# Gates and expert biases as one row, a selection matrix by one copy, a total moved from ScalarE to VectorE

## The chip, the cores and the metric

The kernel runs on the 8 cores of one Trainium2 chip. Each core has its own 4 batches of the input and a full copy of all weights; the cores don't talk to each other. The time is that of the slowest core, in microseconds (us) of the device. A core has five engines that run side by side and wait for each other through semaphores: TensorE (PE, with its weight loads as PEld), VectorE (DVE), ScalarE (ACT), GpSimd (POOL) and SyncE (SP). SP, ACT and POOL issue DMA transfers; each of the three has a queue of its own (in the profile q1 is SP's, q10 ACT's, q0 POOL's), and all run on the core's 16 DMA engines.

## What is computed

```python
# x: 32 batches of 128 tokens x 256; ctx_1024 the same shape; 8 cores, 4 batches each
x = x + jnp.tanh(g_xattn[0]) * align(ctx_1024, layernorm(x))
x = x + jnp.tanh(g_ffn[0])   * moe(layernorm(x))

def align(small, large):                 # per batch
    D = sqrt(max(aa + bb - 2 a @ b.T, 0))            # 128 x 128 distances
    R = dtw_cost(D)                                  # D[i,j] + min(up, left, diagonal)
    path = backtrack(R)                              # from (127,127) to (0,0)
    return zeros.at[j].add(small[i])                 # along the path

def moe(X):
    shared = silu(X @ sW1 + sb1) @ sW2 + sb2
    logits = einsum('btd,ed->bte', X, routing_W) + expert_bias
    act = sqrt(softplus(logits));  top 2 of 8 experts keep their act as weight
    return shared + sum over experts of weight * (silu(X @ rW1[e] + rb1[e]) @ rW2[e] + rb2[e])
```

`g_xattn` and `g_ffn` are one number each, `expert_bias` is 8 numbers.

## The kernel before

A core works through stages that follow each other, with the preparation of the next ones put beside them.

**Distances (0 to about 19 us).** SP issues the loads of x and of the context batch by batch, then the weights (`w1f`, `w2f`). ACT issues the load of the first context batch and, between its own computations, ten small loads (`small_loads`, lines 573 to 586), the last three of which are the expert biases and the two gates, each one spread over 128 partitions by the transfer. All ten, and SP's two loads of `w2f`, count on one semaphore, `w_in`. VectorE takes mean and variance of each batch (`stats`), GpSimd makes 1/sqrt of them (`root_of`), VectorE normalises, TensorE turns tokens and context, ACT or VectorE take them out of PSUM. VectorE also makes a reversed copy of each turned batch (`reverse`, L1167), and the token norms (L1159); TensorE needs all four norms (L845), and the reversed copy of its batch, for the products (L864). VectorE turns each batch's product to squared distances (`guard`, L1176), ACT takes the roots in three groups (batch 0; batches 1 and 2; batch 3; `roots`, L523) into `Dst`.

**Spreading the distances.** Eight transfers from SBUF to SBUF (`send`, L312) move `Dst` into `Dall`, where a row of the dynamic program lies across partitions: four by SP (batches 0 and 1), three by GpSimd (batch 2 and half of 3), one by ACT. GpSimd's queue holds before them the constants that it makes, among them `sel3`: a 24 x 8 x 128 matrix with a one where the partition, modulo 8, is the expert's number. TensorE uses it only near the end (`gate_rows`), to spread the experts' weights.

**Dynamic program (70 rows).** VectorE waits for all eight transfers (in front of the first L1293) and then makes one row after the other. Then it walks the path back (L1355, 63 steps), two tables ahead. Beside these ACT and TensorE scale and split the weights and form the products with tokens and context that the last stage needs.

**Experts.** Masks from the path, second normalisation, routing, and 9 experts (8 and the shared one); the output leaves in two transfers.

All scales of the 16-bit parts come from sums of squares. The context's and tokens' sum is 4 numbers in PSUM (`pCsum`); ACT adds them up (`squares_total`, L540), and GpSimd goes on from `ctot` after its three transfers (L409). The order of the work is fixed by hand: each engine's instructions run in the order in which its block of the code has them.

Of the kernel before, what the change touches and what calls it, by code (L numbers as in the profile page):

```python
# [5 lines left out]
ALU = mybir.AluOpType  # L6
ACT = mybir.ActivationFunctionType
# [6 lines left out]
P = 128  # L14
# [14 lines left out]
def build_kernel(nc, x, ctx_in, g_xattn, g_ffn, routing_W, expert_bias, sW1, sb1, sW2, sb2,  # L29
# [23 lines left out]
    with ctx:  # L53
# [38 lines left out]
        ebias = sb("ebias", [P, E])  # L92
        gates = sb("gates", [P, 2])
        gtanh = sb("gtanh", [P, 2])
# [12 lines left out]
        outg = sb("outg", [P, 2])  # L107
        ctot = sb("ctot", [P, 1])
        wjunk = sb("wjunk", [P, NE])
        wpart = sb("wpart", [P, 2, 4])  # L110
# [20 lines left out]
        rank = sb("rank", [P, B, E])  # L131
        sel3 = sb("sel3", [3 * E, E, P], BF16)
        spreadM = sb("spreadM", [P, 2, QB, P], F16)

# [77 lines left out]

        lane_c, consts, dall_init = sem("lane_c"), sem("consts"), sem("dall_init")
        x_in = [sem(f"x_in{b}") for b in range(B)]
# [132 lines left out]
        def _(pool):  # L347
# [21 lines left out]
            for b in range(B):  # L369
# [6 lines left out]

            nc.gpsimd.memset(sel3[:, :, :], 0.0).then_inc(lane_c, 1)
            nc.gpsimd.memset(half[:, :], 0.5).then_inc(consts, 1)
# [5 lines left out]
                           allow_small_or_imprecise_dtypes=True).then_inc(lane_c, 1)  # L384
            pool.wait_ge(lane_c, 4)
            nc.gpsimd.memset(iotaL[:, 0:1], BIG).then_inc(consts, 1)
            for k in range(3):
                pool.wait_ge(lane_c, 4 + k)
                nc.gpsimd.affine_select(out=sel3[:, :, :], in_=sel3[:, :, :], compare_op=ALU.not_equal, fill=1.0,
                                        base=-E * k, pattern=[[-1, E], [0, P]],  # L390
                                        channel_multiplier=1).then_inc(lane_c if k < 2 else consts, 1)

# [103 lines left out]
        def _(act):  # L496
# [40 lines left out]

            def squares_total():
                act.wait_ge(csum_ps, 1)
                nc.scalar.activation(wjunk[:, 0:B], pCsum, ACT.Copy, accum_out=ctot[:, :]).then_inc(csum_r, 1)  # L540

            def centred(b):
# [31 lines left out]
            def small_loads(b):  # L574
                if b == 0:
                    act.dma_start(b1row[0:E, :], rb1).then_inc(w_in, 16)
                    act.dma_start(b1row[E:NE, :], sb1.rearrange("(a h) -> a h", a=1)).then_inc(w_in, 16)
                    act.dma_start(b2[0:E, :], rb2).then_inc(w_in, 16)
                elif b == 1:
                    act.dma_start(b2[E:NE, :], sb2.rearrange("(a h) -> a h", a=1)).then_inc(w_in, 16)  # L580
                    act.dma_start(rw[:, :], routing_W).then_inc(w_in, 16)
                elif b == 2:
                    act.dma_start(ebias[:, :], expert_bias.rearrange("(a e) -> a e", a=1).to_broadcast([P, E])).then_inc(w_in, 16)
                    act.dma_start(gates[:, 0:1], g_xattn.rearrange("(a e) -> a e", a=1).to_broadcast([P, 1])).then_inc(w_in, 16)
                else:
                    act.dma_start(gates[:, 1:2], g_ffn.rearrange("(a e) -> a e", a=1).to_broadcast([P, 1])).then_inc(w_in, 16)

# [11 lines left out]
            send(act, 3, 1, dall[2])  # L599
            squares_total()  # L600
            nc.scalar.preload_act_table_set("silu_and_others")
# [22 lines left out]
            def gate_tanh():  # L624
                act.wait_ge(w_in, 16 * W_LOADS)
                nc.scalar.activation(gtanh[:, :], gates[:, :], ACT.Tanh).then_inc(gt_r, 1)

# [9 lines left out]
            def turned_weights():  # L637
                act.wait_ge(prep_T, 1)
                nc.scalar.copy(rwF[:, :, :], pPrep[:, 0:KT * E].rearrange("p (k e) -> p k e", e=E)).then_inc(rwF_r, 1)
                nc.scalar.copy(b1[:, :], pPrep[:, 32:32 + NE]).then_inc(rwF_r, 1)  # L640

            def small_squares():
                act.wait_ge(rwF_r, 2)
                nc.scalar.activation(wjunk[:, :], b1[:, :], ACT.Square, accum_out=wpart[:, 0, 3:4]).then_inc(wsum_r, 1)
                act.wait_ge(wsum_r, 3)
                nc.scalar.activation(wjunk[:, 0:E], ebias[:, :], ACT.Square, accum_out=wsum[:, 4:5]).then_inc(wsum_r, 1)
                act.wait_ge(wsum_r, 4)
# [172 lines left out]
        def _(pe):  # L820
# [140 lines left out]
            for k in range(KT):  # L961
                nc.tensor.transpose(pPrep[:, E * k:E * k + E], rw[:, P * k:P * k + P], ident[0:E, 0:E])
            nc.tensor.transpose(pPrep[:, 32:32 + NE], b1row[:, :], ident[0:NE, 0:NE]).then_inc(prep_T, 1)
            fill(0)
# [150 lines left out]
            second(0, range(0, B // 2))  # L1115
            pe.wait_ge(consts, 10)
            pe.wait_ge(cfT_r, 1)
# [16 lines left out]
        def _(dve):  # L1134
# [79 lines left out]

            dve.wait_ge(consts, 5)
            for h, lane in ((0, 0), (1, SIDE)):
                for n, value in enumerate((1.0, 4.0)):
                    nc.vector.tensor_scalar(lanes14[:, h, n, :], ident[:, lane::QUAD], value, None, ALU.mult).then_inc(lanes14_r, 1)
# [295 lines left out]
```

## Time and profile before

| | before |
|---|---|
| time, median of 3 runs | 134.54 us (134.54, 134.54, 135.98) |
| the profiled execution, own time | 135.92 us |
| its span (slowest core, first to last instruction) | 134.1 us |
| spans of the 8 cores | 129.0 to 134.1 us |
| VectorE busy in the slowest core | 105.4 us (79%) |
| TensorE | 97.9 us (73%) |
| ScalarE | 92.6 us (69%) |
| GpSimd | 64.8 us (48%) |

The shares are over the whole span. The cores run the same program on data of the same size, but each has a trace of its own; a core's row is taken from the trace of that core. All times in rows are microseconds from the start of the core's span.

### The profile page before, as it was taken

Reading aid. Unit: us, or ns where it says so; the run is one execution under the profiler, and the core shown is the slowest. Engines: PE = TensorE matmul, PEld = TensorE weight load, DVE = VectorE, ACT = ScalarE, POOL = GpSimd, SP = SyncE. Lnnn points to the kernel's source line nnn. Section 1 sums busy time; section 2 is a strip of 40 time slices with the busy share of each in tenths; the row PEclk is TensorE's granted clock in tenths of the full one; section 3 lists DMA queues with packets and bytes.
Section 4 is the critical chain, followed back from the end, with each engine's and each line's share of the span. In section 5 each row is a group of like instructions: output and inputs, shape, how many; then the busy total and the mean of one; then the engine's idle time right before and its main releaser. Section 6 shows DMA issues by size and latency. Waiting matters only on the chain. (4 is left out here: it accounts for less than half of the span.)

```text
span 134.1 us, 2853 instructions; the slowest of 8 cores (129.0 to 134.1 us)
## 1 busy us (share of the span) xinstructions
PE 97.9 (73%) x769; PEld 71.0 (53%) x769; DVE 105.4 (79%) x734; ACT 92.6 (69%) x232; POOL 64.8 (48%) x108
## 2 busy tenths in 40 slices
PE   3997800119874374689759998998199998999980
PEld 3797800119433152547446654455088996686760
DVE  5479497099999999999998999999846499886230
ACT  3425773757889988787679999976945295977300
POOL 7459769110871000000005999999954143484620
PEclk9999985556999955559995999999955999999999
DMA  3785484100000000000000000000000000000005
GB/s 97 188 228 159 118 242 67 23 2 0 0 2 0 0 2 0 0 7 0 0 2 5 2 0 0 0 2 8 0 5 0 0 5 0 0 0 5 0 0 156
DMA packets 6775, 4.45 MB, mean 33 GB/s; under 512 B 1658, under 2 KB 6736, under 8 KB 6760
## 3 DMA queue, kind: packets, MB, share of 16 engines
q1 hardware_dynamic: 5808, 3.97, 10.7%
q10 hardware_dynamic: 760, 0.19, 0.8%
q0 software_dynamic: 192, 0.11, 0.7%
q8 instruction: 6, 0.10, 0.3%
q14 instruction: 9, 0.07, 0.3%
HBM read 3.44 MB, written 0.52 MB: 30 GB/s over the span
## 5 line engine op out<-in xcount | busy, mean ns | idle before, releaser
L1355 DVE SCALAR_TENSOR_TENSOR junk<-bank,VZ,table 128x128 f32<-128x128 f32 x63 | 22.1, 351 | 2.4
L402 POOL TENSOR_TENSOR b2rest<-b,b2part 9x256 f32<-9x256 f32 x1 | 0.7, 658 | 31.1 <-ACT b2part L676 31.1
L1293 DVE TENSOR_TENSOR arena<-arena 128x32 f32<-128x32 f32 x70 | 12.3, 175 | 4.2 <-DMA Dall<-Dst 4.2
L1299 DVE TENSOR_TENSOR_SCAN arena<-arena,Dall 128x33 f32<-128x33 f32 x70 | 15.3, 218 | 0.0
L402 POOL TENSOR_TENSOR Dall<-xnT,Dall 128x512 f16<-128x512 f32 x9 | 10.4, 1158 | 8.5 <-ACT Dall L802 6.5
L611 ACT ACTIVATE run_add<-LF 128x64 f16<-128x64 f16 x35 | 9.0, 256 | 6.2 <-DVE LF L1260 6.0
L1081 PE MATMUL bank<-w,Dall 128*128 128x256 f16 x108 | 13.0, 273 | 0.3 <-issue 0.3
L955 PE MATMUL bank<-RL,spreadM 128*128 128x128 f16 x64 | 10.9, 249 | 3.0 <-DVE RL L1269 3.0
L402 POOL TENSOR_TENSOR made<-xn,made 128x384 f16<-128x384 f32 x13 | 11.6, 905 | 0.1
L1081 PEld LDWEIGHTS bank<-w,Dall 128*128 128x128 f16 x108 | 10.0, 98 | 2.7 <-issue 1.3
L567 ACT CAST made<-bank 128x384 f16<-128x384 f32 x24 | 11.4, 474 | 0.0
L956 PE MATMUL bank<-RL,spreadM 128*128 128x128 f16 x64 | 10.9, 249 | 0.0
L620 ACT ACTIVATE table<-bank 128x512 f16<-128x512 f32 (+1 forms) x17 | 9.6, 570 | 1.0 <-PE bank L956 1.0
L1302 DVE STREAM_SHUFFLE arena<-arena 128x1 f32<-128x1 f32 x68 | 10.2, 150 | 0.0
L1269 DVE TENSOR_TENSOR_SCAN RL<-run_add,run_min 128x66 f16<-128x66 f16 x35 | 10.0, 284 | 0.1
L955 PEld LDWEIGHTS bank<-RL,spreadM 128*128 128x128 f16 x64 | 6.9, 110 | 5.3 <-DVE RL L1269 5.1
L1056 PE MATMUL bank<-identh,made 128*128 128x128 f16 x72 | 9.2, 232 | 0.0
L898 PE MATMUL bank<-w,xTs 128*128 128x384 f16 x24 | 8.9, 372 | 0.3 <-ACT w L572 0.3
L1056 PE MATMUL bank<-mask,made 128*128 128x128 f16 x72 | 9.2, 231 | 0.0
L898 PE MATMUL bank<-w,cTs 128*128 128x384 f16 x24 | 7.9, 330 | 1.3 <-ACT xn L552 0.8
L899 PE MATMUL bank<-w,xTs 128*128 128x384 f16 x24 | 8.8, 368 | 0.0
L900 PE MATMUL bank<-w,xTs 128*128 128x384 f16 x24 | 8.6, 360 | 0.0
(299 smaller groups left out, 330.7 us busy)
## 6 DMA issues: line engine op xcount, KB each, us to landing
w1f<-L_ffn_rW SPq DMA_DIRECT2D x2, 512.0 KB, 7.7
w2f<-L_ffn_rW SPq DMA_DIRECT2D x1, 1024.0 KB
xt<-x SPq DMA_DIRECT2D x4, 128.0 KB, 4.2
out<-sq SPq DMA_DIRECT2D x2, 256.0 KB, 2.8
ct<-ctx SPq DMA_DIRECT2D x3, 128.0 KB, 4.6
Dall<-Dst SPq DMA_DIRECT2D x4, 35.0 KB
ct<-ctx ACTq DMA_DIRECT2D x1, 128.0 KB, 3.7
w1f<-L_ffn_sW SPq DMA_DIRECT2D x1, 128.0 KB, 5.2
```

The source lines that it names most:

```text
L402: return nc.gpsimd.tensor_tensor(o, whole, high, ALU.subtract)
L567: nc.scalar.copy(item_half(n, 0), item_bank(n)).then_inc(high_r, 1)
L898: nc.tensor.matmul(o, lhsT(0, i), rhs(0, i), start=(i == 0), stop=False)
L955: nc.tensor.matmul(pTab[g % 3][:, q, :], spreadM[:, 0, q, :], RL[:, rows, 0:W], start=True, stop=False)
L956: mm = nc.tensor.matmul(pTab[g % 3][:, q, :], spreadM[:, 1, q, :], RL[:, rows, 1:W + 1], start=False, stop=True)
L1056: mm = nc.tensor.matmul(o, made[:, kind, part, k, e, :], rhs, start=(kind == 0 and part == 0), stop=(kind == 1 and part == 1))
L1081: mm = nc.tensor.matmul(pY[k], halves[:, s % 3, a, S * k:S * k + S], w2[:, b, (s - 1) % NE, :], start=(s == 0 and k % 2 == 0 and (a, b) == ...
L1269: nc.vector.tensor_tensor_scan(RL[:, rows, :].rearrange("p t w -> p (t w)"), run_add[:, rows, :].rearrange("p t w -> p (t w)"), run_min[:, ...
L1293: nc.vector.tensor_tensor(M[:, t, 1:W + 1], R[:, t, 1:W + 1], R[:, t, 0:W], ALU.min).then_inc(mrow, 1)
L1299: nc.vector.tensor_tensor_scan(R[:, t + 1, :], M[:, t, :], Dall[:, :, t], BIG, ALU.min, ALU.add).then_inc(costs, 1)
L1302: nc.vector.stream_shuffle(M[:, t + 1, 0:1], R[:, t, W:W + 1], shift[1]).then_inc(mrow, 1)
L1355: nc.vector.scalar_tensor_tensor(out=junk[:, :], in0=far_iota, scalar=VH[:, i + 1:i + 2], in1=table[:, i, :], op0=ALU.is_le, op1=ALU.mult, ...
```

## The change

The three broadcasting loads become three loads into one row of 10 numbers on one partition. TensorE multiplies a column of ones with that row and so puts the 10 numbers on all partitions in PSUM; tanh reads the gates there, and ACT copies the expert biases to SBUF. `sel3` is made from three 24 x 8 pieces of the identity matrix, added by two small additions, and one copy that repeats each number 128 times, instead of a memset and three selects over the whole matrix. The sum of the 4 numbers `pCsum` is taken by VectorE, ahead of its constants, instead of by ACT behind its transfer.

```diff
-            nc.gpsimd.memset(sel3[:, :, :], 0.0).then_inc(lane_c, 1)
+            parts3 = slice(0, 3 * E)
+            nc.gpsimd.tensor_tensor(third[:, :], ident[parts3, 0:E], ident[parts3, E:2 * E], ALU.add).then_inc(sel_r, 1)
+            pool.wait_ge(sel_r, 1)
+            nc.gpsimd.tensor_tensor(third[:, :], third[:, :], ident[parts3, 2 * E:3 * E], ALU.add).then_inc(sel_r, 1)
+            pool.wait_ge(sel_r, 2)
+            nc.gpsimd.tensor_copy(sel3[:, :, :], third[:, :].unsqueeze(2).to_broadcast([3 * E, E, P])).then_inc(sel_r, 1)
...
-            for k in range(3):
-                pool.wait_ge(lane_c, 4 + k)
-                nc.gpsimd.affine_select(out=sel3[:, :, :], in_=sel3[:, :, :], compare_op=ALU.not_equal, fill=1.0,
-                                        base=-E * k, pattern=[[-1, E], [0, P]],
-                                        channel_multiplier=1).then_inc(lane_c if k < 2 else consts, 1)
...
-            def squares_total():
-                act.wait_ge(csum_ps, 1)
-                nc.scalar.activation(wjunk[:, 0:B], pCsum, ACT.Copy, accum_out=ctot[:, :]).then_inc(csum_r, 1)
...
-                    act.dma_start(ebias[:, :], expert_bias.rearrange("(a e) -> a e", a=1).to_broadcast([P, E])).then_inc(w_in, 16)
-                    act.dma_start(gates[:, 0:1], g_xattn.rearrange("(a e) -> a e", a=1).to_broadcast([P, 1])).then_inc(w_in, 16)
+                    act.dma_start(one_row[:, 0:E], expert_bias.rearrange("(a e) -> a e", a=1)).then_inc(w_in, 16)
+                    act.dma_start(one_row[:, E:E + 1], g_xattn.rearrange("(a e) -> a e", a=1)).then_inc(w_in, 16)
...
-                    act.dma_start(gates[:, 1:2], g_ffn.rearrange("(a e) -> a e", a=1).to_broadcast([P, 1])).then_inc(w_in, 16)
+                    act.dma_start(one_row[:, E + 1:E + 2], g_ffn.rearrange("(a e) -> a e", a=1)).then_inc(w_in, 16)
...
-                act.wait_ge(w_in, 16 * W_LOADS)
-                nc.scalar.activation(gtanh[:, :], gates[:, :], ACT.Tanh).then_inc(gt_r, 1)
+                act.wait_ge(prep_T, 1)
+                nc.scalar.activation(gtanh[:, :], pPrep[:, 48 + E:48 + E + 2], ACT.Tanh).then_inc(gt_r, 1)
...
+                nc.scalar.copy(ebias[:, :], pPrep[:, 48:48 + E]).then_inc(eb_r, 1)
...
-            nc.tensor.transpose(pPrep[:, 32:32 + NE], b1row[:, :], ident[0:NE, 0:NE]).then_inc(prep_T, 1)
+            nc.tensor.transpose(pPrep[:, 32:32 + NE], b1row[:, :], ident[0:NE, 0:NE])
+            nc.tensor.matmul(pPrep[:, 48:48 + E + 2], ones[0:1, :], one_row[:, :], start=True, stop=True).then_inc(prep_T, 1)
...
+            dve.wait_ge(csum_ps, 1)
+            nc.vector.tensor_scalar(vsum[:, :], pCsum, 1.0, 0.0, ALU.mult, ALU.add, accum_out=ctot[:, :]).then_inc(csum_r, 1)
```

On GpSimd, between the constants and the three transfers `Dall<-Dst`, the instructions stood like this before (`sel` is `sel3`, sizes are partitions x elements):

```order
L374 TENSOR_SCALAR cen<-ident 128x128
L375 MEMSET cen 128x128
L377 MEMSET sel 24x1024
L378 MEMSET half 128x32
L379 IOTA iotaS 128x128
L381 IOTA rank 128x32
L383 IOTA iotaL 128x128
L386 MEMSET iotaL 128x1
L389 AFFINE_SELECT sel<-sel 24x1024 x3
L312 DMA Dall<-Dst 4x32x70 x3
```

The same place on GpSimd with the change:

```order
L376 TENSOR_SCALAR cen<-ident 128x128
L377 MEMSET cen 128x128
L380 TENSOR_TENSOR third<-ident 24x8
L382 TENSOR_TENSOR third<-third,ident 24x8
L384 CAST sel<-third 24x1024
L385 MEMSET half 128x32
L386 IOTA iotaS 128x128
L388 IOTA rank 128x32
L390 IOTA iotaL 128x128
L393 MEMSET iotaL 128x1
L314 DMA Dall<-Dst 4x32x70 x3
```

Two small additions and one copy of 1024 elements stand where the memset stood, and nothing is left between the last constant and the transfers.

On ACT, in the distances stage, the small loads stand between the context's squares (`sq`) and copies (`cT`); before:

```order
L503 ACTIVATE sq,csq<-ct 128x256
L508 COPY cT<-bank 128x256
L583 DMA ebias<-L_ffn_expert_bias 128x8
L584 DMA gates<-g_xattn 128x1
L503 ACTIVATE sq,csq<-ct 128x256
L508 COPY cT<-bank 128x256
L586 DMA gates<-g_ffn 128x1
```

With the change:

```order
L505 ACTIVATE sq,csq<-ct 128x256
L510 COPY cT<-bank 128x256
L581 DMA one_row<-L_ffn_expert_bias 1x8
L582 DMA one_row<-g_xattn 1x1
L505 ACTIVATE sq,csq<-ct 128x256
L510 COPY cT<-bank 128x256
L584 DMA one_row<-g_ffn 1x1
```

The three loads keep their places in the queue; what they write shrinks from 128 partitions to one.

## Rows read from the trace of the kernel before

**Rows 1.** Spans and granted clock of three of the cores

```profile
core 0: 134.1 us, clock 0.860
core 1: 133.9 us, clock 0.844
core 3: 130.7 us, clock 0.856
```

**Rows 2.** Timelines of VectorE, first row L1293, on cores 0, 1, 3, 4: start, us, what

```profile
26.98 0.19 DVE L1293 TENSOR_TENSOR arena<-arena 128x32 f32<-128x32 f32 x1 [4.18 <-DMA Dall<-Dst]
27.68 0.19 DVE L1293 TENSOR_TENSOR arena<-arena 128x32 f32<-128x32 f32 x1 [6.19 <-DMA Dall<-Dst]
25.23 0.19 DVE L1293 TENSOR_TENSOR arena<-arena 128x32 f32<-128x32 f32 x1 [2.13 <-DMA Dall<-Dst]
23.86 0.19 DVE L1293 TENSOR_TENSOR arena<-arena 128x32 f32<-128x32 f32 x1 [2.65 <-DMA Dall<-Dst]
```

**Rows 3.** Timelines of ACT's queue, its transfer of `Dst`, cores 1, 3, 4

```profile
17.13 0.66 ACTq L312 DMA_DIRECT2D Dall<-Dst  x1
18.92 0.65 ACTq L312 DMA_DIRECT2D Dall<-Dst  x1
17.01 0.66 ACTq L312 DMA_DIRECT2D Dall<-Dst  x1
```

**Rows 4.** Timelines of SP's queue, cores 1 and 4

```profile
8.99 0.43 SPq L327 DMA_DIRECT2D w2f<-L_ffn_rW  x1
13.89 8.11 SPq L312 DMA_DIRECT2D Dall<-Dst  x4
...
13.63 3.13 SPq L312 DMA_DIRECT2D Dall<-Dst  x4
```

**Rows 5.** Timelines of TensorE at the wait for `w_in`, cores 1 and 4

```profile
24.09 0.37 PE L962 MATMUL bank<-ident,rw 8*128 8x8 f32 x2 [9.15 <-DMA w2f<-L_ffn_rW]
19.07 0.38 PE L962 MATMUL bank<-ident,rw 8*128 8x8 f32 x2 [4.24 <-DMA gates<-g_ffn]
```

**Rows 6.** Stretches, core 1 then core 4; last columns: DMA engines' busy share, GB/s

```profile
9.00:11.00 2.00, 2.00 (x20) 2.00 (x20) 1.79 (x9) 1.73 (x8) 1.92 (x5) 1.00 1.01 255
11.00:12.00 1.00, 1.00 (x12) 1.00 (x11) 1.00 (x3) 0.16 (x1) 1.00 (x5) 1.00 0.20 46
13.00:14.00 1.00, 1.00 (x11) 1.00 (x11) 0.47 (x2) 0.77 (x4) 0.86 (x2) 1.00 0.12 23
...
12.00:13.00 1.00, 1.00 (x11) 1.00 (x11) 0.61 (x3) 0.72 (x3) 1.00 (x2) 1.00 0.22 48
```

**Rows 7.** DMA view, core 1, 11 to 14 us: queue, packets, MB, share of 16 engines

```profile
q1 hardware_dynamic: 169, 0.08, 13.5%
q10 hardware_dynamic: 147, 0.00, 2.3%
```

**Rows 8.** Timelines: VectorE core 0; VectorE and ACT core 1

```profile
10.55 1.50 DVE L1167 COPY xnT<-xnT 128x256 f32<-128x256 f32 x1
...
10.11 0.40 DVE L1167 COPY xnT<-xnT 128x256 f32<-128x256 f32 x1
10.57 1.44 DVE L1167 COPY xnT<-xnT 128x256 f32<-128x256 f32 x2
...
8.64 0.42 ACT L503 ACTIVATE sq<-ct 128x256 f32<-128x256 f32 x1 [1.17 <-issue]
```

**Rows 9.** Timeline of GpSimd, core 0

```profile
10.89 0.94 POOL L377 MEMSET sel<- 24x1024 bf16 x1
12.72 3.54 POOL L389 TENSOR_SCALAR_AFFINE_SELECT sel<-sel 24x1024 bf16<-24x1024 bf16 x3
17.87 2.49 POOL L312 DMA_DIRECT2D Dall<-Dst  x3 [1.61 <-ACT Dst L523]
24.08 0.20 POOL L414 TENSOR_TENSOR xs<-xs,vs 128x4 f32<-128x4 f32 x1
```

**Rows 10.** Tile `Dall`, core 0: from a transfer's issue to its landing

```profile
DMA to landing us min/median/max: 3.4/4.2/6.4
```

More of the change, by code:

```diff
@@ L92, in build_kernel @@
         ebias = sb("ebias", [P, E])
-        gates = sb("gates", [P, 2])
+        one_row = sb("one_row", [1, E + 2])
         gtanh = sb("gtanh", [P, 2])
@@ L108, in build_kernel @@
         ctot = sb("ctot", [P, 1])
+        vsum = sb("vsum", [P, B])
         wjunk = sb("wjunk", [P, NE])
@@ L132, in build_kernel @@
         sel3 = sb("sel3", [3 * E, E, P], BF16)
+        third = sb("third", [3 * E, E])
         spreadM = sb("spreadM", [P, 2, QB, P], F16)
@@ L211, in build_kernel @@
         bank = [ctx.enter_context(nc.psum_tensor(f"bank{i}", [P, 512], F32)) for i in range(8)]
-        lane_c, consts, dall_init = sem("lane_c"), sem("consts"), sem("dall_init")
+        lane_c, consts, dall_init, sel_r, eb_r = sem("lane_c"), sem("consts"), sem("dall_init"), sem("sel_r"), sem("eb_r")
         x_in = [sem(f"x_in{b}") for b in range(B)]
@@ L384, in _ @@
                            allow_small_or_imprecise_dtypes=True).then_inc(lane_c, 1)
-            pool.wait_ge(lane_c, 4)
+            pool.wait_ge(lane_c, 3)
             nc.gpsimd.memset(iotaL[:, 0:1], BIG).then_inc(consts, 1)
-            for k in range(3):
-                pool.wait_ge(lane_c, 4 + k)
-                nc.gpsimd.affine_select(out=sel3[:, :, :], in_=sel3[:, :, :], compare_op=ALU.not_equal, fill=1.0,
-                                        base=-E * k, pattern=[[-1, E], [0, P]],
-                                        channel_multiplier=1).then_inc(lane_c if k < 2 else consts, 1)
             count = [0]
@@ L599, in _ @@
             send(act, 3, 1, dall[2])
-            squares_total()
             nc.scalar.preload_act_table_set("silu_and_others")
@@ L645, in small_squares @@
                 act.wait_ge(wsum_r, 3)
+                act.wait_ge(eb_r, 1)
                 nc.scalar.activation(wjunk[:, 0:E], ebias[:, :], ACT.Square, accum_out=wsum[:, 4:5]).then_inc(wsum_r, 1)
@@ L1115, in _ @@
             second(0, range(0, B // 2))
-            pe.wait_ge(consts, 10)
+            pe.wait_ge(sel_r, 3)
             pe.wait_ge(cfT_r, 1)
```

## The prediction

> **What bounds the kernel now.** I read first the spans of all cores, since the time is that of the slowest: they differ by 5 us (129.0 to 134.1) on the same program [rows 1]. Then the timeline of VectorE, for where the cores part. They part at one place: the start of the dynamic program, at 23.86 us on core 4, 25.23 on core 3, 26.98 on core 0 and 27.68 on core 1 [rows 2]. What follows is nearly the same on all: span less that start is 107.1 us on core 0, 106.2 on core 1, 105.5 on core 3. So a microsecond at the start of the dynamic program on the late cores is a microsecond of the time, and little else that the change touches is. Each of these first rows waits for a transfer of `Dst`, 2.1 to 6.2 us long, with VectorE idle.
>
> Which of the eight transfers is late differs. ACT issues its one at 17.01 us on core 4, 17.13 on core 1, 18.92 on core 3 [rows 3]. Core 1 is as early there as core 4, and still starts 3.8 us later. SP's queue tells why: its four transfers take 8.11 us to issue on core 1, 3.13 on core 4 [rows 4]; they stand in the queue behind the 1152 KB of `w2f`. TensorE's wait for `w_in` ends at 24.09 us on core 1 (last: `w2f`) and at 19.07 on core 4 [rows 5]. So on the late cores the path is: loads of `w2f`, then SP's transfers behind them; on the early ones it is the squared distances, the roots, and the transfers of GpSimd and ACT.
>
> Why is `w2f` late? Its second load was issued by 9.4 us on core 1 [rows 4], and the engines moved 255 GB/s up to 11 us. Then comes a hole: busy share 0.20 from 11 to 12 us, 0.12 from 13 to 14, at 46 and 23 GB/s; core 4 has 0.22 at 48 GB/s in one such microsecond, 12 to 13 [rows 6]. In core 1's hole, 11 to 14 us, the loads of SP's queue are 169 packets with 0.08 MB, and ACT's queue has 147 packets with no bytes to speak of [rows 7]: at this time the ACT queue holds only the loads of the biases and gates, 3 x 128 pieces of 32 or 4 bytes, which all cores read from the same addresses. Their own busy share is 2.3%, so they don't fill the engines; what they might do is hold them, waiting for an answer each, with the large loads behind.
>
> **The change, part by part.**
>
> *Small loads.* 384 pieces become three. If the hole is theirs, it goes: on core 1 the stretch 11 to 14 us moved 0.09 MB, where 3 us at 255 GB/s are 0.76 MB; that is 2.6 us of loading that `w2f` gets back on a late core, and somewhat more where 14 to 15 us is also thin. SP's transfers then land up to 2.6 us or more earlier, 27.68 - 2.6 = 25.1 us or below, which meets the other limit, that of ACT and GpSimd, next. The other end: by busy time alone the pieces are worth 0.07 us (2.3% of 3 us). I take the first end, since the hole lies on every core, opens when these packets run, and lies at different distances behind the issue of `w2f`.
> The Trainium skill has a rule against it (*DMA: Bandwidth & Descriptors*, on queues, rings and completion order): an engine takes turns between its queues packet by packet. By that rule small packets would take their turns only and the large loads go on beside them; the gain would be the 0.07 us end. It has its place as the second rival.
>
> *Issue on ACT.* The three loads' issue keeps ACT from its next square for 1.17 us on core 1 [rows 8]. Most of this goes. It buys nothing by itself: in this stretch the products wait for VectorE's norms and TensorE's own order, and ACT is idle again before the roots. Cover gone, it would be worth at most those 1.17 us.
>
> *`sel3` on GpSimd.* The row of VectorE's reversed copy on core 0 reads 1.50 us at 10.55, on core 1 0.40 us at 10.11 and then 1.44 us for the next two [rows 8]. It ends 0.2 us behind the memset of `sel3`, 10.89 to 11.83 [rows 9]. On cores 0 and 3 this copy stands ahead of the token norms, and TensorE, VectorE and ACT all wait for those; on cores 1 and 4 the norms slip in before. The memset goes; in its place come two additions, each 0.20 us by the nearest small one [rows 9] and, by my estimate, 0.1 more for its wait, and the copy of 1024 elements. The trace doesn't have that copy. Bounds: 0.94 us, the memset of the same tile that only writes; above, twice the select, which has the tile as input and output (3.54 / 3 = 1.18 us each), 2.4 us. I take 1.2, the select, as the nearest. It starts at about 10.89 + 0.6 = 11.5 on core 0, when the norms (behind a copy of 10.55 + 0.40, so by 11.1) are done, and meets the last reversed copies instead: they end at about 11.5 + 1.2 + 0.4 = 13.1; today they follow the copy that ends at 12.05 and two more of 0.40 make 12.85, so they lose 0.25. The norms come 1.1 us earlier, the roots of batches 1 and 2 then hang on ACT itself, and ACT's and GpSimd's transfers gain some 0.5 us (an estimate, half of the 1.1) on cores of the kind of 0 and 3, and lose 0.1 on the kind of 1 and 4. That the three selects go (3.54 us) is worth nothing: GpSimd then waits 1.61 us for the roots anyway on core 0 [rows 9].
> The Trainium skill's page *SBUF — State Buffer* (who interferes with whom) has the rule behind these rows: a fast SBUF copy of VectorE and a GpSimd instruction share a port pair, held for the whole instruction. With the one-input rate of *GPSIMD Engine Reference* (section 3.1), about 1.8 cycles an element, the new copy would be 1.5 us, an estimate; the last reversed copies would end at about 13.4.
>
> *The total on VectorE.* One instruction of 4 columns and its accumulator read, at most the 0.4 us that such a pair costs elsewhere, against 2.1 to 6.2 us in which VectorE then waits for the transfers [rows 2]. The sum is in PSUM by then. GpSimd takes it up only behind its three transfers, so it starts nothing earlier. With the cover gone it would cost 0.4 us. ACT loses a pair of the same size behind its transfer and gains a copy of 8 columns later; on no path.
> *TensorE's row product* and the later tanh: `w_in` is complete by 24.1 us even on core 1 [rows 5], the tanh stands behind the first rows of the dynamic program at 28. Nothing.
>
> **The sum.** On the late cores SP's path falls below that of ACT and GpSimd, so that one decides everywhere. Core 3 has the latest ACT transfer, 18.92; less 0.5 is 18.4. From this issue to the start of the dynamic program the early cores take 25.23 - 18.92 = 6.3 and 23.86 - 17.01 = 6.85 us; mean 6.6: start at 25.0. With less queued before them I allow 0.3 less: 24.7. Plus 105.5 to 107.1, middle 106.3: span 131.0. The profiled execution took 1.8 us more than its span (135.92 against 134.1): 132.8 us, 3.1 below its own time. That execution is 1.0% above the median of the runs shown, 134.54; the late cores' start must have been about 1.4 us earlier in the median run, and since it is the late cores' spread that the change takes away, I take the whole sum as the time and not its ratio: **132.7 us**, 1.4% under the median. Own range: 131.6 (the transfers at 6.3, the remainder at 105.5) to 133.8 (at 6.85 and 107.1, less rounding).
>
> **Rivals.**
> 1. *The transfers land at their quickest.* The tile's own view has 3.4 us at the least, 4.2 in the middle [rows 10]. GpSimd's last transfer is issued by 17.87 + 2.49 = 20.4 on core 0, 19.9 with the 0.5; landing 3.4 later is 23.3, span 129.6, time 131.4. For it: the engines would be nearly empty then. Against it: core 4's are at 18 us too, and it still starts at 23.86.
> 2. *The hole is not the small loads'.* They may only be the packets that still get through while the memory serves eight cores' weights. Then `w2f` stays late, SP's transfers decide as now, and the gain is noise of a few tenths: 134.3 us. For it: busy share of 2.3%. Against it: the hole opens as they start. The rule on turns between queues, from the page of the Trainium skill above (*DMA: Bandwidth & Descriptors*), would give this case.
> 3. *Slower.* On cores of the kind of 0 and 3 the new copy starts just ahead of VectorE's token norms instead of 0.4 us behind them, and holds them for its whole length, as the memset held the copy in front of them. With the upper end, 2.4 us, the norms come at 11.5 + 2.4 = 13.9 on core 0's clock, 1.9 us later than today's 12.05, and everything behind them too: ACT's transfer on core 3 at 18.92 + 1.9 = 20.8, the start at 27.4, the span 133.7, the time 135.5 us, with the hole or without. It decides if the additions take over 0.4 us less than I say, or the norms as much more, and the copy is longer than about 0.6 us. For it: the mechanism is in the trace. Against it: VectorE's and GpSimd's order here both hang on the same value, so the 0.4 us is the same on all of them.
>
> **How the numbers follow.** Forecast 0.61, rival 1 0.11, rival 2 0.22, rival 3 0.06. The range takes rival 2's value and most of rival 1's: 131.3 to 134.8, leaving out rival 3 and the tails. A measurement of this kernel tells about 2% from no change, 131.85 and 137.2 us. Faster by over 2%: rival 1 and a seventh of the forecast, 0.11 + 0.09 = 0.20. Slower by over 2%: not even rival 3 reaches it; 0.02 for its unknowns. Within: 0.78.
>
> **What would show it.** Right: no microsecond between 11 and 15 us with a DMA share under 0.5 on any core; `w_in` complete by 20 us everywhere; SP's four transfers issued in under 4 us; the starts of the dynamic program within 1.5 us of each other, at 23.5 to 25. For GpSimd: a copy near 1.2 us and no reversed copy of 1.5 us ahead of the norms. Wrong: the hole stays with the small loads gone, or `w2f` is early and the transfers still land past 26 us.

## The result and the profile after

The changed kernel takes 133.37 us in the median (133.24 to 133.63, 4 runs) where the kernel before, run beside it, takes 135.26 (134.54 to 136.45, 4 runs). The ratio is 0.988, with a 95% interval of 0.983 to 0.993: a real gain of 1.2%, less than the 2% called faster. Run again beside three variants, it was 133.56 (6 runs), ratio 0.989 (0.984 to 0.993). The profiled execution took 133.24 us, 1.8 more than its span. The forecast was 132.7 with a range of 131.3 to 134.8.

The spans have closed up [rows 1]: 128.4 to 131.4 us, where it was 129.0 to 134.1. First VectorE's first row of the dynamic program (now L1295) on cores 0, 1, 3, 4; the last bracket is the idle time before it and what ended it [rows 2]:

```profile
23.03 0.19 DVE L1295 TENSOR_TENSOR arena<-arena 128x32 f32<-128x32 f32 x1 [1.89 <-DMA Dall<-Dst]
24.18 0.19 DVE L1295 TENSOR_TENSOR arena<-arena 128x32 f32<-128x32 f32 x1 [2.83 <-DMA Dall<-Dst]
24.54 0.19 DVE L1295 TENSOR_TENSOR arena<-arena 128x32 f32<-128x32 f32 x1 [3.12 <-DMA Dall<-Dst]
24.35 0.19 DVE L1295 TENSOR_TENSOR arena<-arena 128x32 f32<-128x32 f32 x1 [2.88 <-DMA Dall<-Dst]
```

The late cores gain 3.95 and 3.5 us here (0 and 1), the early ones 0.7 and -0.5 (3 and 4). The row is still released by a transfer. Next the queues: SP's four transfers on core 1 [rows 4], then ACT's one on cores 1, 3 and 5 [rows 3]:

```profile
13.33 3.42 SPq L314 DMA_DIRECT2D Dall<-Dst  x4
16.99 0.66 ACTq L314 DMA_DIRECT2D Dall<-Dst  x1
17.07 0.66 ACTq L314 DMA_DIRECT2D Dall<-Dst  x1
17.52 0.66 ACTq L314 DMA_DIRECT2D Dall<-Dst  x1
```

SP needs 3.4 us on every core, no longer up to 8.1. The hole is gone. Stretches of core 1 after (columns as in [rows 6]), then its DMA view from 11 to 14 us [rows 7]:

```profile
11.00:12.00 1.00, 1.00 (x11) 1.00 (x11) 0.67 (x3) 0.23 (x2) 0.93 (x2) 1.00 0.99 257
13.00:14.00 1.00, 1.00 (x11) 1.00 (x11) 0.47 (x2) 0.39 (x2) 0.00 (x0) 1.00 0.91 201
11.00:15.00 4.00, 3.81 (x35) 3.72 (x34) 2.15 (x11) 2.51 (x8) 1.76 (x7) 1.00 0.93 245
```

```profile
q1 hardware_dynamic: 918, 0.71, 94.2%
q10 hardware_dynamic: 6, 0.00, 0.1%
```

SP's loads move 0.71 MB in the 3 us that moved 0.08 before. TensorE's wait for `w_in` on cores 1 and 5 [rows 5]:

```profile
19.05 0.38 PE L961 MATMUL bank<-ident,rw 8*128 8x8 f32 x2 [4.24 <-DMA w2f<-L_ffn_rW]
21.44 0.38 PE L961 MATMUL bank<-ident,rw 8*128 8x8 f32 x2 [6.09 <-DMA one_row<-g_ffn]
```

GpSimd on core 0 [rows 9], and VectorE's reversed copies there [rows 8]:

```profile
10.29 0.28 POOL L380 TENSOR_TENSOR third<-ident 24x8 f32<-24x8 f32 x1
10.65 0.19 POOL L382 TENSOR_TENSOR third<-third,ident 24x8 f32<-24x8 f32 x1
10.90 1.03 POOL L384 CAST sel<-third 24x1024 bf16<-24x1024 f32 x1
16.05 2.45 POOL L314 DMA_DIRECT2D Dall<-Dst  x3 [3.36 <-ACT Dst L525]
...
9.77 0.40 DVE L1167 COPY xnT<-xnT 128x256 f32<-128x256 f32 x1
10.23 0.28 DVE L1167 COPY xnT<-xnT 128x256 f32<-128x256 f32 x1
10.69 0.31 DVE L1167 COPY xnT<-xnT 128x256 f32<-128x256 f32 x1 [0.17 <-ACT xnT L514]
```

No copy reads over 0.55 us on any core, and the last of them ends 0.1 to 0.2 us into the new copy.

**What the experiments are read by.** A start of the dynamic program comes eight times in every profile, and it lies ahead of 36 us. That matters here: in the runs of the three parts and in some later ones, cores stood at a granted clock of 0.81 from 36 us on, which lengthens their time, so for these the time is set aside and only what lies before is compared, and the medians given further on leave such executions out. The table gives per profile the mean and the latest of the eight starts, what SP's loads moved from 11 to 15 us (mean of the cores), and when ACT's and the last of SP's transfers were issued.

| kernel | mean start | latest | KB, 11 to 15 us | ACT's starts | SP's four done |
|---|---|---|---|---|---|
| before | 26.14 | 27.68 | 524 | 17.0 to 18.9 | 16.8 to 22.0 |
| changed | 23.85 | 24.54 | 1079 | 16.8 to 17.5 | 16.5 to 17.3 |
| changed, again | 24.14 | 24.63 | 980 | 17.0 to 18.1 | 16.8 to 17.9 |
| small loads alone | 24.23 | 24.82 | 1006 | 16.8 to 18.3 | 16.7 to 18.0 |
| `sel3` alone | 24.84 | 25.51 | 554 | 17.0 to 17.6 | 16.8 to 19.4 |
| total alone | 25.66 | 27.18 | 491 | 16.6 to 18.7 | 16.8 to 21.0 |
| changed + 384, same address | 25.52 | 26.22 | 523 | 16.6 to 17.9 | 16.6 to 19.7 |
| changed + 384, own addresses | 24.31 | 25.00 | 958 | 17.0 to 18.6 | 16.7 to 18.3 |
| changed + 128, same address | 24.67 | 25.73 | 869 | 16.8 to 17.7 | 16.7 to 19.0 |

The first and the sixth row should differ by nothing but the total, and the second and third are one kernel: a mean start is good to 0.3 to 0.5 us.

### The profile page after: what moved, and what is told of

It is laid out like the page before. It is cut to its first block and busy times, and to the rows that moved or that the text cites. A ratio compares the mean times of both kernels' runs of the same rounds, so it can differ in the third digit from the quotient of the medians.

```text
span 131.4 us, 2856 instructions; the slowest of 8 cores (128.4 to 131.4 us)
## 1 busy us (share of the span) xinstructions
PE 99.1 (75%) x771; PEld 71.1 (54%) x771; DVE 104.9 (80%) x736; ACT 92.1 (70%) x231; POOL 62.4 (48%) x107
## 5 line engine op out<-in xcount | busy, mean ns | idle before, releaser
L1357 DVE SCALAR_TENSOR_TENSOR junk<-bank,VZ,table 128x128 f32<-128x128 f32 x63 | 22.1, 351 | 2.4
L1301 DVE TENSOR_TENSOR_SCAN arena<-arena,Dall 128x33 f32<-128x33 f32 x70 | 14.8, 211 | 0.0
L1295 DVE TENSOR_TENSOR arena<-arena 128x32 f32<-128x32 f32 x70 | 11.8, 168 | 3.2 <-DMA Dall<-Dst 3.1
L1304 DVE STREAM_SHUFFLE arena<-arena 128x1 f32<-128x1 f32 x68 | 9.7, 142 | 0.0
L897 PE MATMUL bank<-w,xTs 128*128 128x384 f16 x24 | 9.3, 387 | 0.3 <-ACT w L570 0.3
L898 PE MATMUL bank<-w,xTs 128*128 128x384 f16 x24 | 9.4, 391 | 0.0
L899 PE MATMUL bank<-w,xTs 128*128 128x384 f16 x24 | 9.1, 378 | 0.0
L1056 PE MATMUL bank<-identh,made 128*128 128x128 f16 x72 | 8.4, 221 | 0.0
L1056 PE MATMUL bank<-mask,made 128*128 128x128 f16 x72 | 8.4, 220 | 0.0
```

The costliest lines, as they stand in the source:

```text
L897: nc.tensor.matmul(o, lhsT(0, i), rhs(0, i), start=(i == 0), stop=False)
L1056: mm = nc.tensor.matmul(o, made[:, kind, part, k, e, :], rhs, start=(kind == 0 and part == 0), stop=(kind == 1 and part == 1))
L1295: nc.vector.tensor_tensor(M[:, t, 1:W + 1], R[:, t, 1:W + 1], R[:, t, 0:W], ALU.min).then_inc(mrow, 1)
L1301: nc.vector.tensor_tensor_scan(R[:, t + 1, :], M[:, t, :], Dall[:, :, t], BIG, ALU.min, ALU.add).then_inc(costs, 1)
L1357: nc.vector.scalar_tensor_tensor(out=junk[:, :], in0=far_iota, scalar=VH[:, i + 1:i + 2], in1=table[:, i, :], op0=ALU.is_le, op1=ALU.mult, ...
```

## Experiments: the three parts, one at a time

**Small loads alone.** The kernel before with

```diff
-act.dma_start(ebias[:, :], expert_bias.rearrange("(a e) -> a e", a=1).to_broadcast([P, E]))
+act.dma_start(one_row[:, 0:E], expert_bias.rearrange("(a e) -> a e", a=1))
```

and the same for both gates, TensorE's row product and the copy and tanh from PSUM.

> The kernel before with one part of the change: expert_bias and the two gates are loaded as one row and spread by TensorE; sel3 and the total stay as they were. Theory (the hole from 11 to 15 us is the 384 broadcast pieces): no microsecond from 11 to 15 us under 200 GB/s on any core, SP's four transfers take 3.4 us to issue everywhere instead of 3.1 to 8.1, and the dynamic program starts by 25.3 us on every core (today 26.98 and 27.68 on cores 0 and 1), bound there by ACT's transfer, still issued at up to 18.9 us. Span about 25.2 + 106.5 = 131.7 to 132.5, time 133.5 to 134.3, 0.6 to 1.2 us under the kernel before. Rival (the hole has another cause and went with sel3 or by chance): hole and 8 us on SP's queue stay, time as before.

Measured: latest start 24.82 us, SP's transfers issued in 3.0 to 3.4 us on all eight cores, 1006 KB in the four microseconds, and all that with the 1.50-us copy in place on six of eight cores. The hole isn't wholly gone, and the 200 GB/s expected (200 KB in every microsecond) was missed on four cores: three of them have a microsecond at 102 to 158 KB, the fourth one at 176 (the changed kernel has 172 on core 7 and, in its second profile, 102 on core 4). The loads are the larger part of the gain: 1.9 of the 2.3 us by which the mean start moves. The expectation took ACT's late transfer (18.3 us here) to hold the start at 25.3; it came at 24.8.

**`sel3` alone.** The kernel before with

```diff
-nc.gpsimd.memset(sel3[:, :, :], 0.0).then_inc(lane_c, 1)
+nc.gpsimd.tensor_copy(sel3[:, :, :], third[:, :].unsqueeze(2).to_broadcast([3 * E, E, P])).then_inc(sel_r, 1)
```

the two additions ahead of it, and without the three selects.

> The kernel before with the second part alone: sel3 by two additions and one copy, not a memset and three selects; the 384 broadcast pieces stay. Theory (the memset of sel3 holds the reversed copy ahead of the token norms): no reversed copy longer than 0.5 us, ACT's transfer issued by 17.6 us on all cores (today up to 18.92); the hole and the late SP transfers stay, so the late cores still start the dynamic program at 26.5 to 27.5 us and the time is that of before less 0 to 0.5 us. Rival 1 (this part is the whole gain): time 133.4 as with the full change, SP's transfers early. Rival 2 (the stretched copy has another cause): it stays at 1.5 us and ACT's transfer at 18.9 us.

Measured: ACT's transfer by 17.6 us everywhere, as the theory has it, and the hole as deep as before (554 KB). But seven cores start at 24.4 to 25.5, the latest a microsecond under the 26.5 to 27.5 that the theory had for the late cores, since `w_in` is complete by 21.9 us there, where the late cores before had it at 23.6 to 24.2. With the same 0.55 MB from 11 to 15 us in both, I can't say why; one profile each, and the same wait ends between 19.4 and 23.9 us in the run of the total, where nothing of it was changed. So the 1.3 us by which the mean start moves here can't be put down to `sel3` in whole, and this 1.3 and the 1.9 of the small loads don't add up to the 2.3 of both. Five cores still have a long reversed copy (0.98 to 1.13 us), so "none longer than 0.5" was wrong: there the third or fourth copy falls on the new one.

What the stretched copy had cost can be read off without a start. From the start of the first reversed copy to that of the last instruction of the squared distances the kernel before takes 6.78 us on core 0 (9.48 to 16.26) and 5.73 on core 1; this run takes 5.74 on core 0 (8.88 to 14.62), and small loads alone still 6.78 (8.61 to 15.39). Two rows each of core 0, small loads alone (VectorE, GpSimd), then `sel3` alone:

```profile
9.67 1.50 DVE L1170 COPY xnT<-xnT 128x256 f32<-128x256 f32 x1
10.02 0.94 POOL L377 MEMSET sel<- 24x1024 bf16 x1
```

```profile
9.94 0.40 DVE L1168 COPY xnT<-xnT 128x256 f32<-128x256 f32 x1
11.07 1.03 POOL L383 CAST sel<-third 24x1024 bf16<-24x1024 f32 x1
```

The whole 1.05 us of the stretch goes into ACT's and GpSimd's transfers, on the cores that had it (five of eight before): from the first reversed copy to the issue of ACT's transfer core 0 takes 9.12 us before (9.48 to 18.60) and 8.07 here (8.88 to 16.95).

**The total alone.**

```diff
-nc.scalar.activation(wjunk[:, 0:B], pCsum, ACT.Copy, accum_out=ctot[:, :]).then_inc(csum_r, 1)
+nc.vector.tensor_scalar(vsum[:, :], pCsum, 1.0, 0.0, ALU.mult, ALU.add, accum_out=ctot[:, :]).then_inc(csum_r, 1)
```

> The kernel before with the third part alone: VectorE, not ACT, adds up the squares' total. Theory: nothing, the ratio is within 0.5% of 1 (134.6 to 135.9 us), since VectorE waits over 1.5 us for the transfers behind it on every core. Rival: it takes VectorE's time ahead of the dynamic program, 0.2 to 0.4 us slower with all starts moved by as much.

Measured: hole, SP's queue and late cores as before; the mean start 0.5 us earlier, which is the scatter. Nothing, within what a profile can tell; whether the time stays within the 0.5% expected is not shown, since it is among those set aside. In the changed kernel the pair is these two rows of VectorE, core 0:

```profile
15.37 0.10 DVE L1217 TENSOR_SCALAR_CACHE_REDUCE vsum<-bank 128x4 f32<-128x4 f32 x1
15.40 0.08 DVE L1217 DVE_READ_ACCUMULATOR vsum<-bank 128x1 f32 x1
```

## Experiments: what makes the hole

The prediction said that the pieces are "read from the same addresses", without a run to show that this is what matters. Three runs put small pieces back into the changed kernel, on ACT's queue where they had been, into a tile that nothing reads.

```diff
+act.dma_start(extra_t[:, 0:E], expert_bias.rearrange("(a e) -> a e", a=1).to_broadcast([P, E])).then_inc(extra_s, 16)
+act.dma_start(extra_t[:, E:E + 1], g_xattn.rearrange("(a e) -> a e", a=1).to_broadcast([P, 1])).then_inc(extra_s, 16)
+act.dma_start(extra_t[:, E + 1:E + 2], g_ffn.rearrange("(a e) -> a e", a=1).to_broadcast([P, 1])).then_inc(extra_s, 16)
```

> The changed kernel, with the three loads of the kernel before (384 pieces of 32 or 4 bytes, each piece of a load read from the same address) added again on ACT's queue at the same places, into a tile that nothing reads. Theory (the hole is the broadcast loads'): the hole is back, with two or more microseconds between 11 and 15 us under 100 KB of SP's loads on at least five cores; SP's four transfers end at up to 20 to 22 us (16.5 to 17.3 in the changed kernel), and the dynamic program starts at 25 to 27.7 us on the late cores (23.0 to 24.5 in the changed kernel). Rival (the loads are not the cause, their going only coincided with it): no microsecond under 170 KB, starts as in the changed kernel.

For the second, the sources are `x_v[:, 2, 0:E]`, `x_v[:, 2, 16:17]` and `x_v[:, 3, 16:17]`: the same 384 pieces of 32 or 4 bytes, each from a row of its own.

> As the run with the three broadcast loads added again, but every one of the 384 pieces (same sizes, same queue, same places) is read from an address of its own, a row of x each. Theory A (it is the number of small pieces): hole, SP's transfers and starts as in that run. Theory B (it is that all pieces of a load read one address): no microsecond under 170 KB, SP's transfers done by 17.5 us, starts at 23.0 to 24.6 us.

The third has the load of `g_xattn` alone.

> The changed kernel with one of the three loads added again, the 128 pieces of 4 bytes of g_xattn. If the hole goes by the number of pieces, it is a third as large: 11 to 15 us moves about 0.25 to 0.3 MB less on no core, the least microsecond is at 100 to 200 KB, and the starts are at most 0.9 us later than in the changed kernel (23.9 to 25.4 us). Rival (a hole only opens once many pieces stand behind each other): traffic and starts as in the changed kernel, 23.0 to 24.6 us.

Core 1 from 11 to 15 us, last columns share and GB/s: the changed kernel has 0.93 and 245 (above); with 384 pieces of the same addresses, with 384 of their own, with 128 of the same:

```profile
11.00:15.00 4.00, 4.00 (x38) 4.00 (x37) 2.21 (x10) 2.51 (x9) 2.07 (x8) 1.00 0.31 81
```

```profile
11.00:15.00 4.00, 4.00 (x39) 4.00 (x38) 2.63 (x13) 2.53 (x10) 3.23 (x11) 1.00 0.93 256
```

```profile
11.00:15.00 4.00, 4.00 (x38) 3.98 (x36) 2.02 (x9) 2.35 (x9) 1.94 (x8) 1.00 0.68 183
```

Same number, same sizes, same queue: 81 GB/s against 256. The DMA view of that core from 11 to 14 us, same addresses and then own addresses:

```profile
q1 hardware_dynamic: 374, 0.19, 22.1%
q10 hardware_dynamic: 187, 0.00, 3.0%
```

```profile
q1 hardware_dynamic: 888, 0.72, 86.2%
q10 hardware_dynamic: 215, 0.00, 4.0%
```

So it is not the number of pieces. What differs is that the pieces of a load all read the same few bytes; with it differs the tensor they come from (x in place of the three small ones), and a run in which all pieces read one place of x was not made. The rule on turns between queues, which the prediction drew from the Trainium skill (*DMA: Bandwidth & Descriptors*, queues, rings and completion order), agrees with the second run: beside 215 small packets the large ones move 0.72 MB, as in the changed kernel. In the first it fails: the recorded packets of both queues fill a quarter of the three microseconds (22.1% and 3.0%), and the large ones move 0.19 MB. The packets' own busy time (3.0%) does not show what they cost, which is why the busy share of 2.3% in [rows 7] was a poor witness. The dose works too: 128 pieces take about 110 to 210 KB out of the four microseconds, 384 some 460 to 560 (table, against either profile of the changed kernel).

What missed: with 384 pieces of the same addresses back, the transfers of SP were done by 19.7 us, not 20 to 22, and the latest start is 26.2, not 27.7; four cores, not five, had two microseconds under 100 KB (seven had one). With addresses of their own, two cores had microseconds under 170 KB (146 on core 5, 166 on core 6), SP's transfers were done by 18.3 us and not 17.5, and the latest start is 25.0, not 24.6; in its second profile the changed kernel has 102 KB, 17.9 and 24.6 us. So the first is within the scatter, and a cost of a few tenths of a microsecond at the start is not excluded. With 128 pieces the latest start is 25.7, not 25.4, four cores have a microsecond at 76 to 96 KB, not 100 or more, and the loss is under the 0.25 MB expected. One piece size alone, or whether cores disturb each other there, was not tried, and what holds the engines (the memory, or the way to it) is open.

## Experiments: what gives a part back

The changed kernel's slowest cores are no longer those with the latest start alone. The dynamic program takes 39.9 to 40.0 us on cores 1, 2 and 7 and 41.1 to 41.5 on the other five. Waits of VectorE from 24 to 66 us (us in total, times, longest), core 1, then core 3:

```profile
DVE arena L1295 <- DMA Dall<-Dst: 2.8, 1, 2.8
```

```profile
DVE arena L1295 <- DMA Dall<-Dst: 3.1, 1, 3.1
DVE RL L1271 <- ACT run_add L608: 1.4, 2, 0.8
```

And from 31 us, where core 1 is at the upper of TensorE's two levels (granted 1.00, 2.4 GHz) and core 3 at the lower (0.50, 1.2 GHz); columns: PE, PEld, DVE, ACT, POOL busy, granted clock, DMA share, GB/s:

```profile
31.00:34.00 3.00, 2.55 (x7) 1.36 (x8) 3.00 (x33) 2.50 (x8) 2.82 (x5) 1.00 0.00 0
...
31.00:34.00 3.00, 2.70 (x7) 1.45 (x7) 3.00 (x34) 2.35 (x8) 2.07 (x5) 0.50 0.00 0
```

```profile
L931 PE MATMUL bank<-cT,cen_scaled 128*128 128x512 f32 x8 | 3.6, 592 | 0.0
L565 ACT CAST cTs<-bank 128x512 f16<-128x512 f32 x2 | 1.2, 586 | 1.0 <-PE bank L931 1.0
...
L931 PE MATMUL bank<-cT,cen_scaled 128*128 128x512 f32 x6 | 4.6, 932 | 0.0
L565 ACT CAST cTs<-bank 128x512 f16<-128x512 f32 x1 | 0.6, 586 | 2.4 <-PE bank L931 2.4
```

The last fence is taken from 28 to 37 us. On core 3 (below the dots) the six of its eight context products that fall into it take 932 ns in place of 592, ACT waits 2.4 us for them in place of 1.0, and its `run_add`, which stands behind in its queue, comes too late for VectorE. TensorE had been idle for 4.0 to 7.6 us ahead of the first product that follows (L923, ahead of the context products), on either kind of core. Over all 112 cores of the fourteen profiles this splits cleanly: where the clock was up for good within 7.4 us of the start, the program takes 39.8 to 40.0 us (75 of 76 cores; the other has 42.1, and comes below); where only 10.9 to 12.1 us behind it, 41.05 to 41.62 (35 cores); one core at 10.3 us has 40.4. It isn't the change's doing: 5 of 8 cores in its first profile, 4 in its second, 2 before, 4 with small loads alone, 4 with the total alone, 1 with `sel3` alone. Part comes back by itself: over the 70 cores without idle products and without the 0.81, span less start is 106.3 us where the clock rose early (43) and 107.1 where late (27).

Four runs fill TensorE's wait with products of 128 by 128 that compute nothing used. First 12 behind its preparation of the small weights:

```diff
+pe.wait_ge(d2_r, 2 * B)
+raise_clock(12, pAB[1])
```

> The changed kernel with 12 idle products of 128 by 128 more on TensorE behind its preparation of the small weights, at 18 to 27 us, where it otherwise waits; they compute nothing that is used. In the changed kernel the dynamic program takes 39.9 us on cores 1, 2 and 7, whose granted clock goes to 1.00 at 30.1 to 30.5 us, and 41.1 to 41.5 on the other five, where it goes there only at 34.2 to 36.4. Theory (the late rise is what makes VectorE wait for ACT, which waits for TensorE): with TensorE busy the clock is at 1.00 by 30.5 us on all cores, the dynamic program takes 39.9 us on all, and the time is 132.2, 1.2 us under the changed kernel. Rival 1 (the clock doesn't follow this work): rise times as now, time 133.4. Rival 2 (the products delay what stands behind them on TensorE's queue): the first context products come over 0.5 us later and the time is 133.6 to 134.5.

Measured: the clock goes to 1.00 at 21 to 29 us on all cores, but falls again on five of them at 24.6 to 26.7 us, and three programs still take 40.4, 41.4 and 41.4 us. Neither theory nor rival 1: the clock follows the work, and falls again on the cores with the longer gaps behind it (2.0 to 4.7 us; the other three have 1.1 us or none). So the next has 12 there and 8 more ahead of the context products:

```diff
+raise_clock(12, pAB[1])
+pe.wait_ge(dall[2], 16)
+raise_clock(8, pAB[1])
```

> The changed kernel with idle products on TensorE at two places: 12 behind its preparation, as in the earlier run, and 8 more once ACT's transfer has landed, just ahead of its first context product. With 12 alone the clock went to 1.00 and fell again by 24.6 us on two cores, where the dynamic program still took 41.4 us. Theory (what TensorE does just before the context products sets when the clock is up in them): no core rises later than 30.1 us, the dynamic program takes 40.0 us on all eight cores. Rival (the rise is a matter of chance per core): at least two cores rise past 33 us and take 41.1 to 41.5. The time, if the cores are undisturbed: 132.0 to 132.6 under the theory, 133.4 under the rival.

Measured: 133.85 us, one run. No core rises later than 30.1, and seven programs take 40.0. Core 6 takes 42.1: its `w_in` came at 23.5 us, so twenty products stood ahead of its context products. Here rival 2 of the run before (the products delay what stands behind them) shows. The third keeps only six, behind the landing:

```diff
+pe.wait_ge(d2_r, 2 * B)
+pe.wait_ge(dall[2], 16)
+raise_clock(6, pAB[1])
```

> The changed kernel with idle products on TensorE at one place alone: 6, once ACT's transfer has landed, just ahead of its first context product. With 12 and 8 seven of eight cores had a dynamic program of 40.0 us, and one of 42.1, since its preparation came at 23.5 us and the 20 products delayed the context products behind it. Theory: 6 products, 1.3 to 2.6 us, end before the context products are due on all cores and bring the rise of the clock forward: no dynamic program over 40.4 us, time 132.2 to 132.8. Rival 1 (too little to raise the clock): 3 to 5 cores at 41.1 to 41.5 as in the changed kernel, time 133.4. Rival 2 (what is gained in the dynamic program is given back behind it, where the clock falls earlier): 40.0 us everywhere, but span less start still 106.8 us in the mean, and time 133.4.

Measured: 133.08 us (6 runs), ratio to the kernel before 0.986 (0.982 to 0.990); the changed kernel beside it 133.56. The difference of the means is 0.59 us, with an interval of about 0.06 to 1.11 worked out from six runs each: an improvement at the edge of what is told. It lies above the 132.2 to 132.8 expected. In the profiled execution all eight programs take 39.9 to 40.0 us, and span less start is 105.6 us in the mean (106.8 and 106.5 in the two profiles of the changed kernel), so what is gained is not given back, as rival 2 had it. That execution is the quickest of the six (132.21); of the other five (132.80 to 133.53) there is no trace, and whether no core rose late in them is not shown. TensorE of core 3, and the stretch from 28 us there:

```profile
23.86 2.90 PE L824 MATMUL bank<-ident,ones 128*128 128x128 f32 x12 [5.10 <-DMA Dall<-Dst]
26.68 1.65 PE L923 MATMUL bank<-ident,sq 128*128 128x128 f32 x6
...
28.00:31.00 3.00, 2.49 (x19) 2.19 (x19) 3.00 (x35) 2.86 (x13) 0.64 (x2) 0.90 0.00 0
```

Six products (12 records) from 23.9 us, the first product of L923 right behind them (as on all eight cores of this run), granted 0.90 from 28 to 31 us where the changed kernel has 0.50. The gain in time is less than the 1.2 us expected at the start of this series; the 0.8 us by which late and early cores differ above fits that.

**What sets the start now.** GpSimd's two transfers of batch 2 move to SP:

```diff
+            for side in range(2):
+                send(sync, 2, side, dall[0])
-            for b, side in ((2, 0), (2, 1), (3, 0)):
+            for b, side in ((3, 0),):
```

> The changed kernel with GpSimd's first two transfers (batch 2) issued by SP behind its four; GpSimd keeps one. In the changed kernel GpSimd's three are issued by 18.5 to 19.3 us, SP's four by 16.5 to 17.3, ACT's by 17.4 to 18.2, and the program starts 4.5 to 5.8 us behind GpSimd's last. Theory A (the last issue sets the start): the last issue of all is at 17.9 to 18.8 us, the mean start 23.3 us, 0.6 earlier, time 132.6 to 133.0. Theory B (the landing hangs on how full the DMA engines are with the last loads): starts as now, mean 23.9, time 133.4. Rival (SP's transfers stand behind the loads in its queue, so more of them there is worse): on cores where w_in is late the start is 0.5 to 1 us later, time 134.

Measured: 133.80 us (5 runs), ratio 0.990 (0.984 to 0.995), the same as the changed kernel; mean start 24.20, against 24.14. Theory A's own premise failed: SP's last transfer was issued at 18.0 to 21.0 us, where GpSimd's had been at 18.5 to 19.2 (18.7 to 19.8 in the second profile), so this doesn't tell whether an earlier last issue would help. That the start comes no earlier fits theory B but doesn't show it. The rival shows on core 4 at most: SP's last is issued there at 21.0 us, and its start is the latest, 25.0.

Both edits together:

> Both edits together: batch 2's transfers on SP and 6 idle products ahead of the context products. If both theories hold, the mean start is at 23.3 us, all dynamic programs take 40.0 to 40.4, and the time is 131.6 to 132.2, the gains adding up. If the transfers' landing hangs on the load of the engines (theory B of that run) and the gain of the clock is given back, it is 133.4 as in the changed kernel.

Measured: 133.76 us (5 runs), ratio 0.988 (0.981 to 0.994). Nothing adds up. Three cores had a program of 41.2 to 41.3 again. The six products, which wait for ACT's transfer to land, start at 21.8 to 23.7 us here and at 23.3 to 24.9 in the run with them alone. TensorE on cores 1 and 3:

```profile
21.76 2.90 PE L826 MATMUL bank<-ident,ones 128*128 128x128 f32 x12 [4.00 <-DMA Dall<-Dst]
26.71 3.57 PE L925 MATMUL bank<-ident,sq 128*128 128x128 f32 x15 [2.05 <-ACT sq L546]
...
22.32 2.90 PE L826 MATMUL bank<-ident,ones 128*128 128x128 f32 x12 [2.04 <-DMA Dall<-Dst]
26.19 3.78 PE L925 MATMUL bank<-ident,sq 128*128 128x128 f32 x16 [0.97 <-ACT sq L546]
```

They end 2.05 and 0.97 us ahead of L923's first product, and the clock rises at 35.7 and 34.8 us. All eight cores of this run have such a gap, 0.5 to 2.05 us, and three rise late (34.8 to 35.7), two at 31.1 and 31.8; in the run with the six products alone no core has one and none rises later than 28.7. That speaks for the gap. But its size doesn't order the cores: core 4 has 0.77 us and rises at 26.9, core 2 has 0.68 and rises at 35.1. What decides within a run stays open, and an edit that ties the products to L923's first was not run.

## Why the prediction was right, and where it wasn't

*What bounds it, and the hole.* Right: the late cores' path was `w2f` and SP's transfers behind it, the hole was the broadcast loads', and it goes with them. Of the signs named, the lowest DMA share from 11 to 15 us is 0.76 (asked: 0.5; in the second profile core 4 has 0.45 in one microsecond), SP's transfers take 3.4 us (under 4), the starts are 1.5 us apart (23.03 to 24.54, three of them under the 23.5 named). "`w_in` complete by 20 us everywhere" missed on cores 3 and 5 (20.7 and 21.4); nothing hung on it, since these starts are not later. The words "which all cores read from the same addresses" claimed more than a row showed: the runs show that the pieces of one load share an address, and nothing of the cores among each other. Rival 2 fell by the run that puts the same pieces back and brings the hole back. Rival 1 did not occur either: from GpSimd's last issue to the start it is 4.3 to 5.8 us on the eight cores, not 3.4.

*`sel3`.* The mechanism was right: small loads alone keep the stretch, `sel3` alone loses it. Its size was off: "some 0.5 us, half of the 1.1" should have been the whole 1.05, and ACT's latest transfer came at 17.52 us and not at 18.4. The halving had no row behind it. The new copy took 1.03 to 1.11 us (1.2 taken, 0.94 and 2.4 the bounds). The 1.5 us, an estimate from the best case of 1.8 cycles an element on the Trainium skill's page *GPSIMD Engine Reference* (section 3.1), was too long here. The additions took 0.28 and 0.19 on core 0, with 0.06 to 0.08 of waiting each. The prediction had it that the copy meets the last reversed copies; in the changed kernel the last of them has begun when it starts, since they come earlier too (in the second profile core 6 has one of 0.98 us). The rule of the Trainium skill's page *SBUF — State Buffer* (who interferes with whom) on the shared port pair agrees: in `sel3` alone, where they do meet, the copies read 0.98 to 1.13 us. Rival 3 did not occur on any core.

*From ACT's transfer to the start.* Also off, to the other side. The prediction took 6.6 us less 0.3 for emptier queues; on the eight cores it is 6.0 to 7.5, in the mean 6.8, so nothing got shorter. The 6.6 came from two cores; cores 5 and 6 of the same profile have 7.4 and 6.8. On core 3, the latest, it is 17.07 + 7.47 = 24.54. Against 18.4 + 6.3 = 24.7 two terms of the sum missed, by -1.3 and by +1.2 us, and cancelled. That the start came out right is not evidence for its working.

*The remainder.* 106.3 us taken, 106.8 measured in the mean and 106.9 to 107.0 on the slowest cores. The step that failed is "what follows is nearly the same on all", read from three cores that all had an early rise; cores 6 and 7 of the same profile had a dynamic program of 41.2 us, not 39.9, and would have shown the other kind. The 0.6 us that this term was too small is why the span is 131.4 and not 131.0 us though the start was a little earlier than foretold. The late rise fits it (107.1 against 106.3 us above) but is not all of it: with an early rise the term still goes from 105.2 to 107.9 us, and what sets that is open.

*The rest.* The total on VectorE, the row product and the later tanh cost nothing, as foretold. That ACT's issue time "buys nothing" was not run by itself. Its row was misread: the 1.17 us hold the issue of two of the three loads (7.11 to 8.59 us on core 1), the third is issued behind that square, and the wait is still 0.70 us with the change, so less than half of it went. The third or fourth reversed copy waits for ACT's evacuation, so ACT's timing does bear on which side of the new copy it falls.

## What to carry to other kernels

When the DMA engines fall silent in the middle of large loads, look for a load that reads the same few bytes for every partition: here its packets' busy time was 2 to 3% while the large loads fell to between a tenth and a quarter of their bytes. Load such values once and spread them on the chip. When the slowest core's limit falls, read the next stage on all cores, not on those just looked at: here it has two lengths, 1.3 us apart, and which one a core gets goes with when TensorE's clock rises.

## What the runs showed of the hardware that I had not expected

- 384 pieces of at most 32 bytes leave a core 81 GB/s for 4 us if the pieces of each load share an address, and 256 if each has its own (245 without them); SP's loads from 11 to 15 us are 523, 958 and 980 to 1079 KB in the mean of the cores.
- TensorE's granted clock rises either within 7.4 us of the start of the dynamic program or after 10.3 us, with nothing between on 112 cores, 32 of them with idle products added. In one profile each, six products of 0.48 us each with no gap ahead of the next work brought the rise to 27.0 to 28.7 us on all cores; the same six with gaps of 0.5 to 2.05 us left three cores at 34.8 to 35.7.
- Moving two transfers from GpSimd's queue to SP's, behind its large loads, made them no earlier: SP's last issue was at up to 21.0 us.
